# The tail of a decoder layer moved into the block of its cross attention, with the last values, the norm and the biases reordered

## The diff under test

`tail` is taken out as a block and its work is put at the end of `middle`'s block, in buffers that the attention has left. The last two tiles of values stand directly behind the last exponentials; the products of groups 0 to 2 come behind them, the first while ScalarE copies the last values out, the others behind the last `head_sums`. The one of the denominator is added in ScalarE's copy of `pv_ps`, as a bias column kept in `sel`, so VectorE's addition goes; its inverse and product are made in two halves of 128 columns. `x1` is added by TensorE with the identity in PSUM, and the second norm reads PSUM. The rows of the output's bias go into PSUM ahead of the second norm's result. The gates are ordered so that both halves of the state need only three gates each, and no gate waits for a PSUM bank. Small activations of no use to the result (into `rt`) stand where a function table is to be loaded. One half of the result is stored from SyncE's queue, the other from ScalarE's.

```diff
@@ ScalarE: copy of a group, and the tail
                 def x_from_psum(g):
+                    act.wait_ge(keep["sel_loaded"], 16)
                     act.wait_ge(s["pv_done"], KT * (g + 1))
-                    act.copy(X[:, g, :], pX[:]).then_inc(s["x_out"], 1)
+                    act.activation(X[:, g, :], pX[:], ACT.Identity, bias=keep["sel"][:, P:P + 1]).then_inc(
+                        s["x_out"], 1)
 
 
                 for lo in (0, HALF):
...
                 act.activation(V1[:, :, :, HD:HD + 1], zero.broadcast_to([P, KT, H, 1]), ACT.Identity, scale=0.0,
                                bias=1.0).then_inc(s["v1_set"], 1)
                 group_out(len(GROUPS) - 1)
-                act.activation(rt[:], keep["ident"][:, 0:1], ACT.Sqrt)
+                act.activation(rt[:, 0:1], keep["ident"][:, 0:1], ACT.Sqrt)
 
                 value_out(0)
                 norm.scalar(act)
...
                             if t == 2 and hp == 0 and g > 0:
                                 x_from_psum(g - 1)
                 x_from_psum(G - 1)
+                act.activation(rt[:, 1:2], keep["ident"][:, 0:1], ACT.Sqrt)
+                act.wait_ge(keep["ffn_loaded"], 16 * FFN_LOADS)
+                norm2.scalar(act)
+                act.activation(rt[:, 2:3], keep["ident"][:, 0:1], ACT.Sigmoid)
+                for k in range(DK):
+                    act.wait_ge(s["x2T_in"], k + 1)
+                    act.copy(x2T[:, k, :], x2T_ps[k][:, 0:CH]).then_inc(s["x2T_done"], 1)
+                for r, (m, j) in enumerate(ORDER):
+                    act.wait_ge(s["gate_in"], r + 1)
+                    act.activation(gates[:, j, m, :], gate_ps[r][:, 0:CH], ACT.Tanh if GATES[j] == "c" else ACT.Sigmoid,
+                                   bias=keep["gb"][:, j, m:m + 1]).then_inc(s["gate_done"], 1)
+                for t in range(LT):
+                    act.wait_ge(s["h_in"], t + 1)
+                    act.activation(hh[:, t, :], h_ps[t][:, 0:D], ACT.Tanh).then_inc(s["h_done"], 1)
+                act.activation(rt[:, 3:4], keep["ident"][:, 0:1], ACT.Sqrt)
+                norm3.scalar(act)
+                act.wait_ge(s["res_done"], 2)
+                act.dma_start(out[P:CH, :], res[:, 1, :]).then_inc(s["stored"], 16)
...
@@ TensorE: last values and products
                 def head_sums(groups):
 
+                    pe.wait_ge(keep["sel_loaded"], 16)
                     for g in groups:
                         pe.wait_ge(s["x_out"], g + 1)
-                        pe.matmul(heads_sum[g], keep["sel"][:], X[:, g, :], start=True, stop=True).then_inc(
+                        pe.matmul(heads_sum[g], keep["sel"][:, 0:P], X[:, g, :], start=True, stop=True).then_inc(
                             s["sums_in"], 1)
 
                 def out_proj(g):
 
-                    pe.wait_ge(s["on_done"], g + 1)
                     for t in range(LT):
+                        pe.wait_ge(s["on_done"], LT * g + t + 1)
                         mm = pe.matmul(o_ps[t], X[:, g, t * P:(t + 1) * P], keep["wo"][:, g, :], start=(g == 0),
                                        stop=(g == G - 1), skip_group_check=True)
                         if g == G - 1:
...
                         if until == UH and t == KT - 5:
                             max_rows(g + 1)
                         if g == G - 1 and t == 4:
-                            pe.wait_ge(keep["ffn_loaded"], 16 * FFN_LOADS)
                             pe.wait_ge(s["a_max"], UA * G)
                             pe.wait_ge(s["mT_read"], G)
                             head_sums(range(G - 1))
-                        if g == G - 1 and t == KT - 1:
-                            for gg in range(G - 1):
-                                out_proj(gg)
                     assert k == until, (g, k, until)
                     if g == G - 1:
                         for t in (KT - 2, KT - 1):
                             values(g, t)
-                        pe.wait_ge(s["den_set"], G - 1)
+                        pe.wait_ge(keep["ffn_loaded"], 16 * FFN_LOADS)
+                        out_proj(0)
+                        pe.wait_ge(s["den_inv"], LT * (G - 1))
                         head_sums([g])
+                        out_proj(1)
+                        out_proj(2)
+                        for t in range(LT):
+                            pe.matmul(o_ps[t], keep["ident"][:], x1[:, t, :], start=False, stop=False,
+                                      skip_group_check=True)
                         out_proj(g)
...
@@ TensorE: the tail, behind the two branches
+                w, last = keep["w"], len(FFN) - 1
+                pe.wait_ge(s["row_set"], 1)
+                pe.wait_ge(s["on_done"], LT * G)
+                for t in range(LT):
+                    pe.matmul(h_ps[t][:, 0:D], onerow[:], keep["bo"][:], start=True, stop=False, skip_group_check=True)
+                for k in range(DK):
+                    for t in range(LT):
+                        pe.wait_ge(s["x2_done"], t + 1)
+                        mm = pe.transpose(x2T_ps[k][:, t * P:(t + 1) * P], x2[:, t, k * P:(k + 1) * P],
+                                          keep["ident"][:])
+                    mm.then_inc(s["x2T_in"], 1)
+                for r, (m, j) in enumerate(ORDER):
+                    for k in range(DK):
+                        pe.wait_ge(s["x2T_done"], k + 1)
+                        mm = pe.matmul(gate_ps[r][:, 0:CH], w[:, j, k, m * P:(m + 1) * P], x2T[:, k, :], start=(k == 0),
+                                       stop=(k == DK - 1))
+                    mm.then_inc(s["gate_in"], 1)
+                for t in range(LT):
+                    for k in range(DK):
+                        pe.matmul(h_ps[t][:, 0:D], x2T[:, k, t * P:(t + 1) * P], w[:, last, k, :], start=False,
+                                  stop=False, skip_group_check=True)
+                for t in range(LT):
+                    for k in range(DK):
+                        pe.wait_ge(s["c_done"], k + 1)
+                        mm = pe.matmul(h_ps[t][:, 0:D], cs[:, k, t * P:(t + 1) * P], keep["uo"][:, k, :], start=False,
+                                       stop=(k == DK - 1), skip_group_check=True)
+                    mm.then_inc(s["h_in"], 1)
...
@@ VectorE
                     dve.wait_ge(s["sums_in"], G - 1 if g < G - 1 else G)
-                    dve.tensor_scalar(den[:, g, :], heads_sum[g], 1.0, None, ALU.add).then_inc(s["den_set"], 1)
-                    dve.wait_ge(s["den_set"], g + 1)
-                    dve.reciprocal(den[:, g, :], den[:, g, :]).then_inc(s["den_inv"], 1)
-                    dve.wait_ge(s["den_inv"], g + 1)
-                    dve.tensor_tensor(X[:, g, :], X[:, g, :], den[:, g, :], ALU.mult).then_inc(s["on_done"], 1)
+                    for t in range(LT):
+                        at = slice(t * P, (t + 1) * P)
+                        dve.reciprocal(den[:, g, at], heads_sum[g][:, at]).then_inc(s["den_inv"], 1)
+                        dve.wait_ge(s["den_inv"], LT * g + t + 1)
+                        dve.tensor_tensor(X[:, g, at], X[:, g, at], den[:, g, at], ALU.mult).then_inc(s["on_done"], 1)
+                norm2.vector(dve, lambda t: o_ps[t], lambda t: x2[:, t, :], s["o_done"], s["x2_done"])
+                f, i, c = range(len(GATES))
+                for m in range(DK):
+                    dve.wait_ge(s["gate_done"], len(GATES) * (m + 1))
+                    dve.tensor_tensor(ig[:, m], gates[:, i, m], gates[:, c, m], ALU.mult).then_inc(s["ig_done"], 1)
+                    dve.wait_ge(s["ig_done"], m + 1)
+                    dve.scalar_tensor_tensor(cs[:, m, :], gates[:, f, m, :], keep["c0"][:, m:m + 1], ig[:, m, :],
+                                             ALU.mult, ALU.add).then_inc(s["c_done"], 1)
                 for t in range(LT):
-                    dve.wait_ge(s["o_done"], t + 1)
-                    dve.tensor_tensor(keep["r2"][:, t, :], o_ps[t], x1[:, t, :], ALU.add).then_inc(
-                        keep["r2_done"], 1)
+                    dve.wait_ge(s["h_done"], t + 1)
+                    dve.tensor_tensor(r3[:, t, :], hh[:, t, :], x2[:, t, :], ALU.add).then_inc(s["r3_done"], 1)
+                norm3.vector(dve, lambda t: r3[:, t, :], lambda t: res[:, t, :], s["r3_done"], s["res_done"])
...
@@ GpSimd and SyncE
+                sp.wait_ge(s["res_done"], 1)
+                sp.dma_start(out[0:P, :], res[:, 0, :]).then_inc(s["stored"], 16)
+                sp.wait_ge(s["stored"], 16 * LT)
...
+                pool.memset(onerow[:], 1.0).then_inc(s["row_set"], 1)
...
@@ the order of the gates, the loads, and the column added in sel
+ORDER = tuple((m, j) for m in range(DK) for j in (1, 2, 0))
-    sp.dma_start(keep["sel"][:], io["sel"]).then_inc(wl, 16)
+    sp.dma_start(keep["sel"][:], io["sel"]).then_inc(keep["sel_loaded"], 16)
...
-    sel = np.zeros((P, P), np.float32)
+    sel = np.zeros((P, P + 1), np.float32)
     for h in range(HG):
```

(71 more changed lines are left out.)

## The program it belongs to

```python
# cross attention, 16 heads of 16; scores with a bias by positions and a mask
m = jnp.max(scores, axis=-1, keepdims=True)
e = jnp.exp(scores - m)
attn = e / (1.0 + jnp.sum(e, axis=-1, keepdims=True))
out = jnp.einsum('bhqk,bhkd->bhqd', attn, V)
xattn = out.transpose(0, 2, 1, 3).reshape(b, q_len, DIM) @ W_o.T
x = _layernorm(x + xattn)
...
# in_c broadcast is c0; the input has one row on the leading axis, so the scan
# over it has one step
ft = jax.nn.sigmoid(x @ wf.T + c0 @ uf.T + bf)
it = jax.nn.sigmoid(x @ wi.T + c0 @ ui.T + bi)
gt = jnp.tanh(x @ wc.T + c0 @ uc.T + bc)
c = ft * c0 + it * gt
h = jnp.tanh(x @ wo.T + c @ uo.T + bo)
x = _layernorm(x + h)
```

## Baseline

| what | value |
| --- | --- |
| time, median of 3 runs | 490.47 us (490.35 to 507.69) |
| the profiled execution's own time | 490.69 us |
| its span, slowest core (core 2) | 488.9 us |
| spans of the 8 cores | 481.6 to 488.9 us |
| mean granted TensorE clock, by core | 0.913 to 0.929 |
| TensorE matmul busy | 407.0 us (83%) |
| VectorE busy | 382.9 us (78%) |
| ScalarE busy | 313.4 us (64%) |
| GpSimd busy | 129.4 us (26%) |

### Profiler output for the unedited kernel

One profiled execution on the slowest core, in us unless ns is written; L12 is line 12 of the kernel. 1 busy time (PEld: TensorE's weight loads), 2 busy tenths in 40 slices (PEclk: granted clock), 3 DMA queues, 4 the chain that ended last, 5 costly groups with the idle time before them and its releaser, 6 DMA issues. The chain is left out here.

```text
span 488.9 us, 7034 instructions; the slowest of 8 cores (481.6 to 488.9 us)
## 1 busy us (share of the span) xinstructions
PE 407.0 (83%) x2676; PEld 244.0 (50%) x2678; DVE 382.9 (78%) x458; ACT 313.4 (64%) x469; POOL 129.4 (26%) x77
## 2 busy tenths in 40 slices
PE   3999977429599999999999988799747989988765
PEld 2554323119566656656665655378413444444443
DVE  0999699999378999999999899783498977754323
ACT  1566888557997979779797776513112656777242
POOL 0010000000060475665666667810060000000000
PEclk9999989755799999999999998799865999999859
DMA  8484001022420010101010103793425910000000
GB/s 181 118 241 127 0 0 64 0 66 73 127 68 1 2 44 1 43 1 45 2 43 2 44 21 67 111 125 53 105 123 79 232 31 3 2 2 1 1 1 21
DMA packets 22098, 27.77 MB, mean 57 GB/s; under 512 B 7974, under 2 KB 17271, under 8 KB 21656
## 3 DMA queue, kind: packets, MB, share of 16 engines
q1 hardware_dynamic: 20304, 24.73, 21.9%
q0 software_dynamic: 272, 1.64, 0.9%
q10 hardware_dynamic: 1488, 0.93, 0.7%
HBM read 23.97 MB, written 3.30 MB: 56 GB/s over the span
## 5 line engine op out<-in xcount | busy, mean ns | idle before, releaser
L1322 DVE TENSOR_TENSOR weighted<-tiled_ps,duT 128x1024 f32<-128x1024 f32 x112 | 130.6, 1210 | 16.8 <-PE tiled_ps L1086 16.7
L1086 PEld LDWEIGHTS tiled_ps<-ident,decay 128*128 128x128 f32 x896 | 101.0, 145 | 55.5 <-ACT decay L967 36.1
L1086 PE MATMUL tiled_ps<-ident,decay 128*128 128x128 f32 x896 | 116.2, 283 | 7.3 <-DMA place<-in_place 5.3
L967 ACT ACTIVATE decay<-S,A 128x896 f32<-128x896 f32 x124 | 118.3, 1035 | 0.0
L1009 ACT ACTIVATE PT<-exp_ps 128x512 f32<-128x512 f32 (+1 forms) x104 | 55.4, 599 | 42.2 <-PE exp_ps L1173 42.2
L1353 DVE TENSOR_REDUCE half<-max_ps 128x1 f32<-128x802 f32 x64 | 60.3, 986 | 16.8 <-PE max_ps L1149 16.2
L1102 PE MATMUL sum_ps<-weighted,Bm 128*2 128x512 f32 x448 | 62.8, 607 | 10.4 <-DVE weighted L1322 9.1
L1337 DVE TENSOR_TENSOR_SCAN h<-dA,h,dBu 128x256 f32<-128x256 f32 x64 | 54.0, 883 | 1.3 <-DVE h L1328 1.2
L1031 POOL TENSOR_TENSOR hC<-h,C_spread 128x512 f32<-128x512 f32 x28 | 35.8, 1278 | 68.0 <-DVE h L1337 68.0
L1149 PE MATMUL max_ps<-Kg,Qg 99*128 99x401 bf16 x128 | 37.6, 384 | 9.0 <-DVE half L1353 5.0
L1022 POOL TENSOR_TENSOR dBu<-du_own,B_spread 128x1024 f32<-128x1024 f32 x16 | 39.0, 2446 | 0.0
(11 more groups left out here) (163 smaller groups left out, 508.7 us busy)
## 6 DMA issues: line engine op xcount, KB each, us to landing
Kg<-scratch_kd SPq DMA_DIRECT2D x24, 200.1 KB
scratch_kd<-kpart SPq DMA_DIRECT2D x6, 384.0 KB, 3.4
B_spread<-scratch_bcd SPq DMA_DIRECT2D x8, 256.0 KB, 3.8
C_spread<-scratch_bcd SPq DMA_DIRECT2D x8, 256.0 KB, 3.4
xT<-in_xT_before SPq DMA_DIRECT2D x4, 451.0 KB, 8.7
mask_first<-in_mask SPq DMA_DIRECT2D x1, 1601.0 KB, 12.3
mask_in<-in_mask POOLq DMA_DIRECT2D x1, 1601.0 KB, 7.1
ctx<-in_ctxT SPq DMA_DIRECT2D x3, 512.0 KB, 8.5
```

The costliest lines, as they stand in the source:

```text
L967: act.activation(E[:, q % EB, d, :], S[:, d, p * SW:(p + 1) * SW], ACT.Exp, scale=A[:, d, n:n + 1]).then_inc(s["exp_done"], 1)
L1086: mm = pe.transpose(tiled[p % TB][:, j, d * P:(d + 1) * P], E[:, (SPANS * n + b * SPANS // NB) % EB, d, at:at + P], keep["ident"][:])
L1322: dve.tensor_tensor(W[:, p % WB], tiled[p % TB][:], duT[:, 2 * i:2 * i + 2, :], ALU.mult).then_inc(s["mult_done"], 1)
```

## Timing with the edit

Change in run time: -1.1%.

The changed kernel takes 486.51 us (median of 4 runs, 483.59 to 486.85), the kernel before 491.62 us beside it (median of 4 runs, 490.35 to 507.69); the ratio is 0.9885 with a 95% interval of 0.9849 to 0.9921, so the change made the kernel 1.15% faster. One run of the kernel before (507.69 us) and one of the first experiment's five (507.87 us) fell in a slower state of the chip: the ratios leave them out, and without that run the kernel before has a median of 490.47 us, which makes the change 4.0 us faster by the medians and not 5.1. The forecast was 482.2 us, with 480.0 to 485.0 as its range. The profiled execution itself took 486.82 us.

A forecast was written before the change was run, and what follows sets the result against it. Behind the last exponential the tail was taken as one chain of engines in turn; 7.3 us of gains at the old clock plus 1.0 us from the clock made 8.3 us off 490.47, or 482.2 us, range 480.0 to 485.0.

The forecast's parts named there:

- The work up to the second norm: Tail, last exponential to second norm: last head sums about 2.0 us sooner, norm's result about 5.2 us forward.
- the new order of the last values: Attention's end: twelve product matmuls (2.76 us, partly hidden) leave the way; last head sums begin about 2.0 us sooner.
- the copy's added one: Softmax denominator at the attention's end: VectorE's addition, 0.42 us in the timeline, goes.
- the norm from PSUM: Ahead of the second norm: VectorE's addition of x1 goes; with the block change gone, statistics end near 462.1 us.
- the block's end that went: Ahead of the second norm: the change of block goes, part of bringing the norm's result about 5.2 us forward.
- the transposed halves are now copied one by one: Between the transposes and the gates: copying each half by itself gives 0.4 us.
- Taking the bias rows from behind the gates: Behind the gates: two bias steps of 0.62 us leave the way, 1.2 us, with 0.2 us for closer issue.
- The second queue for the store: End of the kernel, storing the result: a second store queue gives about 0.3 us.
- the way to slower: Tail: clock stays 0.50 (2.7 us gates, 3.7 us output products), masked-branch jump shows 1.6 us; 491.2 us.
- The clock: Gates: 7.58 us before, 5.2 at full clock; TensorE idles less ahead, so 1.0 of 2.4 us comes back.
- the premise: Gates: less TensorE idling ahead of them should bring back some of the 2.4 us lost to the low clock.

The follow-up runs named there:

- the first experiment: TensorE's part of the tail written into both branches, so no jump precedes the bias rows, against the changed kernel; 482.49 us against 489.96 for the kernel before, ratio 0.9834.

## Afterwards

### Why the prediction was wrong

The tail is all that lies between the start of the attention's last exponential on a core and the end of its span; its times are medians of the eight cores. It went from 33.5 to 28.1 us.

**What was right.** The work up to the second norm came as forecast. The norm's result was to be 5.2 us sooner and was 5.21 us sooner. The step holds the new order of the last values (2.0 to 2.2 us: with the products of groups 0 to 2 alone put back ahead of the last values, the attention's last product ended 2.0 us later and the tail grew from 28.1 to 30.3 us), the copy's added one, the norm from PSUM and the block's end that went; these others were not measured apart. From the first transpose to the first gate, where the transposed halves are now copied one by one, it took the forecast 0.4 us less. Taking the bias rows from behind the gates was put at 1.4 us and gave 1.6. The second queue for the store was put at 0.3 us; the stretch that holds it, behind the output's last product, went from 5.5 to 5.4 us but was 5.5 us again in two of the five experiments, which all have that queue, so no gain from it is safely shown.

**The step that failed.** The sum behind the forecast of 482.2 us (range 480.0 to 485.0) let TensorE begin the transposes as soon as the norm's result was there. TensorE's jump from the unmasked version of the attention over the masked one, to the tail behind both, had no term in it; it stood only in the way to slower, at 1.6 us beside a clock that stays low. Measured, the transposes begin 2.4 us behind the norm's result, against 0.2 us before. The jump is the main cause of the shortfall: of the 5.2 us won, 2.2 are lost there. With TensorE's part of the tail written into both branches, so that no jump stands on the way, they began at 8.25 us behind the last exponential in place of 11.04, the tail fell from 28.1 to 25.4 us and the kernel took 482.49 us against 489.96 (ratio 0.9834), inside the forecast range. With the jump kept but over one instruction the tail was 25.3 us. Both exclude a semaphore or a bank as the cause, since those waits were unchanged.

**How it could have been read from the trace before.** The jump was priced at 1.6 us from the end of the last product to the next block's first work. The timeline of the kernel before, core 2:

```profile
462.32 0.43 DVE L1458 TENSOR_TENSOR X<-X,den 128x256 f32<-128x256 f32 x1
462.81 2.07 PE L1192 MATMUL max_ps<-ffn_wo,X 128*128 128x256 f32 x4 [2.76 <-DVE X L1458]
...
466.54 1.28 ACT L687 ACT_TABLE_LOAD   x1 [7.31 <-PEq L863]
```

And on three cores the product ended 0.9 us sooner than on the others (8.7 and not 9.6 us behind the start of the last exponential), while the next block began no sooner (11.25 to 11.67 us there, 11.23 to 11.53 us on the others). So the time counts from the last release, VectorE's product that ended at 462.75 us. From there to the next block it is 3.8 us on that core and 3.9 by the median; in the changed kernel, from the same release to the first bias row, 3.8; with no jump or a short one 0.87, which is the last product itself. So the far jump costs 2.95 us by the median (2.65 to 3.2 by core). Part of it was in the old time already: VectorE's statistics waited 1.30 us for TensorE's sequencer on that core. The change took away the block's end, in which the jump lay, but not the jump. In the changed kernel the release comes 5.3 us behind the last exponential; with 3.8 us from there, and the bias rows behind it (1.1 us at full clock, 2.0 at half), the transposes would have been forecast 1.6 to 2.5 us behind the norm's result.

The traces show what comes in meanwhile: in the changed kernel one packet of 0.02 MB in the instruction queue on each of the eight cores, beginning 0.9 to 1.5 us behind the release, and none with the jump over one instruction. The Trainium skill, Runtime: NRT & Kernel Launch, Instruction fetch mechanics, says that code is brought in sequentially and that a taken branch to a place outside what is held must first fetch it. By that rule, the traces agree: the packet is there with the far jump and not with the short one.

**The early bias rows.** They were counted as free, in the shadow of the norm. Behind the jump they are not: they come on top of it, at the lower clock, 2.04 us on five cores of eight. With these two rows alone put back behind the gates the tail was 27.4 us, 0.65 us shorter than with them early. With no jump ahead they did lie in the shadow, 1.1 us at full clock between the last product and the norm's result.

**The clock.** The gates ran in part at a granted clock of 0.50; 1.0 us of the time this cost was to come back, as TensorE would idle less. They took 7.1 us, 0.2 less than before (7.3), though TensorE stood still for only 2.9 us between the last exponential and the transposes, against 7.6 to 8.9 us before; that the jump's pause still lies close ahead of the gates is the likely reason. Where the pause of 2.9 us was removed they took 6.9; where the last pause of 1.0 us was filled as well, by three matmuls of no use, the granted clock held 1.00 on all eight cores, the gates took 5.45 us (5.2 were forecast for full clock), and the tail was 23.9 us. So the premise held, that TensorE's pauses lose the clock, but its size was wrong: a shorter pause did not give back a like share, and even 1.0 us ahead of the transposes was enough on seven cores of eight. Nor does every pause lose it: one core kept 1.00 through that 1.0 us, and with the bias rows put back behind the gates one kept it through 2.7 us. What decides it from core to core stays open. The Trainium skill, TensorE: Matmul & The Clock Gate, Part 1, says that an idle TensorE runs at 1.2 GHz, the lower of its two levels. By that rule, the traces agree in the direction, as the clock fell behind pauses and not where they were filled; on the two cores that kept 1.00 they do not.

**The sum.** 8.3 us were forecast and the tail gave 5.4: 2.2 us for the jump and the rows behind it and 0.8 us for the clock, less 0.1 us of small terms. That is 2.9 us of the 4.3 us between the forecast 482.2 and the measured 486.51 us. The rest lies ahead of the tail: on the slowest core of the profiled execution the last exponential began at 456.76 us, and at 455.23 before. The latest such start of a core was 454.1 to 457.3 us in the five experiments, so this is scatter that the forecast did not allow for; where it comes from was not looked into.

### What to carry to other kernels

Where one engine chooses between two long versions of its code, the work behind the choice pays for the way over the other version: write the latency-bound end into both versions (2.7 us of tail here), or hide the jump under another engine's work that is longer than it (not tried here). A wait of a sequencer is counted from the last thing that released it, not from the end of its engine's last work. And work moved into an engine's idle time is only free if the engine can reach it in that time.

### What the runs showed of the hardware

- A far jump of TensorE (over the masked attention) held it for 2.95 us more than no jump, counted from the last semaphore it waited for to its next matmul behind the products (3.82 us against 0.87); the same jump over one instruction held it for nothing that can be seen. The profile shows the far one as idle time put down to "issue", with one packet of 0.02 MB in the instruction queue.
- A pause of 1.0 us of TensorE, behind bias rows that use a single row of the array and ahead of transposes, was followed by a granted clock of 0.50 for 3 to 4 us on seven cores of eight; with the pause filled it stayed at 1.00 on all eight. One core kept 1.00 through a pause of 2.7 us. Which share the rows and the transposes have in this was not tried.
- The same 24 matmul records of the gates took 5.45 us at 1.00 and up to 8 us where the clock was 0.50 at their start.
